# An attention layer on eight cores: the keys' bf16 parts are copied from SBUF to SBUF, not through DRAM

## The edit

For the keys' parts 0 and 1, the stores to DRAM and the broadcasting loads from it are gone. In their place `spread_keys` issues one DMA from `parts` to `kr` for each term and head half: 64 partitions x 512 keys of bf16, 64 KB, the same form as the copies of part 2 before. SyncE issues 16 of them (part 0 and part 1 of key half 0, part 0 of key half 1), ahead of the loads of `qz`, and ScalarE issues 4 (part 1 of key half 1). TensorE's wait counts the ten copies of a key half.

```diff
-        def store_keys(eng, p, n):
+        def spread_keys(eng, p, n, loaded):
             eng.wait_ge(part_ready[p], n + 2)
-            eng.dma_start(k_parts[p, n].rearrange("e (a t) -> (e a) t", a=PAIRS), parts[:, p, CUTS[n + 1]]
-                          ).then_inc(k_stored[p][n], 16)
-
-        def load_keys(eng, p, n):
-
-            eng.wait_ge(k_stored[p][n], 16)
-            terms = K_TERMS[p].stop - K_TERMS[p].start
-            for h in range(2):
-                src = k_parts[p, n, DK * h:DK * (h + 1), :]
-                eng.dma_start(kr[term_rows(h, K_TERMS[p]), n, :, :].rearrange("p a t -> p (a t)"),
-                              src.unsqueeze(0).broadcast_to([terms] + list(src.shape))).then_inc(k_loaded[n], 16)
...
+            for term in range(K_TERMS[p].start, K_TERMS[p].stop):
+                for h in range(2):
+                    rows = kr[term_rows(h, slice(term, term + 1)), n, :, :]
+                    eng.dma_start(rows.rearrange("p a t -> p (a t)"), parts[HALF * h:HALF * (h + 1), p, CUTS[n + 1]]
+                                  ).then_inc(loaded[n], 16)
...
             store_queries(sp, 0)
-            store_keys(sp, 0, 0)
+            sp.wait_ge(rows_set, 1)
+            spread_keys(sp, 0, 0, k_loaded)
             store_queries(sp, 1)
-            store_keys(sp, 1, 0)
+            spread_keys(sp, 1, 0, k_loaded)
             store_queries(sp, 2)
-            sp.wait_ge(rows_set, 1)
-            load_keys(sp, 0, 0)
+            spread_keys(sp, 0, 1, k_loaded)
             for p in range(NP):
                 sp.wait_ge(q_stored[p], 16)
             sp.wait_ge(qz_zero, 1)
             for h in range(2):
                 sp.dma_start(qz[term_rows(h, slice(0, TERMS)), h, :, :].rearrange("p a t -> p (a t)"),
                              q_terms.rearrange("i (h d a) t -> h i d (a t)", h=2, d=DK)[h]).then_inc(q_loaded, 16)
-            load_keys(sp, 1, 0)
-            load_keys(sp, 0, 1)
-            load_keys(sp, 1, 1)
...
             cut_part(0, 2)
-            store_keys(act, 0, 1)
             cut_part(1, 2)
-            store_keys(act, 1, 1)
+            act.wait_ge(rows_set, 1)
+            spread_keys(act, 1, 1, k_loaded)
...
-                pe.wait_ge(k_loaded[n], 32 * 2)
+                pe.wait_ge(k_loaded[n], K_COPIES * 16)
```

More of the change, by code:

```diff
@@ L48 @@
 ROWS = TERMS * DK
+K_COPIES = 2 * K_TERMS[NP - 2].stop
 HALF = 64
@@ L172, in sem @@
             return ctx.enter_context(nc.semaphore(name))
-        k_parts = nc.dram_tensor("k_parts", (NP - 1, 2, 2 * DK, PAIRS * S // 2), bf16, kind="Internal").ap()
         q_terms = nc.dram_tensor("q_terms", (TERMS, 128, SQ), bf16, kind="Internal").ap()
@@ L265, in layer_kernel @@
         rest_ready = sem("rest_ready")
-        k_stored = [[sem(f"k_stored{p}_{n}") for n in range(2)] for p in range(NP - 1)]
         q_stored = [sem(f"q_stored{p}") for p in range(NP)]
@@ L448, in _ @@
             take_rest(2)
-            load_low_keys(pool, 0)
+            spread_keys(pool, 2, 0, k_low_loaded)
             take_low(2)
-            load_low_keys(pool, 1)
+            spread_keys(pool, 2, 1, k_low_loaded)
             pool.wait_ge(f_loaded, 64)
```

## What the kernel has to compute

```python
def _L0_attn_ref(x, WQ, WK, WV, WO):          # x is the layer-normed input, 2 x 1024 x 128
    Q, K, V = (heads(WQ), heads(WK), heads(WV))   # 16 heads of 8
    score = jnp.einsum('bhqd,bhkd->bhqk', Q, K) / jnp.sqrt(jnp.asarray(D_K, x.dtype))
    score = score + mask                          # causal
    score = score - jnp.max(score, axis=-1, keepdims=True)
    score = jnp.exp(score)
    score = score / jnp.sum(score, axis=-1, keepdims=True)
    out = jnp.einsum('bhqk,bhkd->bhqd', score, V)
    ...
    return out @ WO

xn = _layernorm(x, axis=-1)
x = x + _L0_attn_ref(xn, WQ, WK, WV, WO) + _L0_ffn_ref(xn, kernel, input_scale, kernel_scale, bias)
```

## Where the time went without the edit

| | |
|---|---|
| Time, median of 3 runs | 89.37 us (89.37 to 89.63) |
| Span of the profiled execution (slowest core, core 3) | 87.0 us |
| TensorE busy with matmuls | 58.4 us (67%) |
| VectorE busy | 40.2 us (46%) |
| ScalarE busy | 35.0 us (40%) |
| GpSimd busy | 31.9 us (37%) |
| Chain that ended last, by engine | DMA 38%, TensorE 34%, ScalarE 10% |
| DMA moved in all | 4.33 MB, mean 50 GB/s |

### Profiler output for the unedited kernel

One profiled execution on the slowest core, in us unless ns is written; L12 is line 12 of the kernel. 1 busy time (PEld: TensorE's weight loads), 2 busy tenths in 40 slices (PEclk: granted clock), 3 DMA queues, 4 the chain that ended last, 5 costly groups with the idle time before them and its releaser, 6 DMA issues.

```text
span 87.0 us, 2211 instructions; the slowest of 8 cores (83.9 to 87.0 us)
## 1 busy us (share of the span) xinstructions
PE 58.4 (67%) x774; PEld 30.4 (35%) x774; DVE 40.2 (46%) x122; ACT 35.0 (40%) x53; POOL 31.9 (37%) x50
## 2 busy tenths in 40 slices
PE   2990588899994000038600499999999999899360
PEld 1320244344783000022100144354555565565140
DVE  2673956448763000009600068497698767003220
ACT  0331198582005000005130031475867589898120
POOL 5930733489770037779878720000000003000000
PEclk9999975999999995555555555599999999999965
DMA  0681500444453211111111000000000000000001
GB/s 0 182 194 47 121 0 1 138 134 104 132 132 114 83 77 79 79 56 60 53 53 45 4 0 0 8 0 0 8 0 0 8 0 8 4 8 0 0 0 60
DMA packets 4778, 4.33 MB, mean 50 GB/s; under 512 B 992, under 2 KB 4448, under 8 KB 4608
## 3 DMA queue, kind: packets, MB, share of 16 engines
q1 hardware_dynamic: 3184, 3.02, 11.1%
q10 hardware_dynamic: 1392, 0.92, 4.0%
q0 software_dynamic: 192, 0.26, 1.1%
HBM read 2.89 MB, written 1.05 MB: 45 GB/s over the span
## 4 chain that ended last, share of the span: by engine, by line
DMA 38%; PE 34%; ACT 10%; POOL 5%; issue 5%; DVE 4%; SPq 1%; ACTq 0%; DVEq 0%; POOLq 0%
DMA kr<-k_parts 20%; PE ps L839 11%; DMA k_parts<-parts 11%; PE ps L771 9%; DMA xs<-xk 8%; PE ps L820 6%; POOL rest L437 4%; PE ps L775 4%; ACT probs L535 3%; ACT parts L496 3%; ACT L508 1%; DVE xn L306 1%; POOL parts L441 1%; PE ps L798 1%; PE ps L882 1%
## 5 line engine op out<-in xcount | busy, mean ns | idle before, releaser
L620 DVE TENSOR_REDUCE half_max<-ps 128x1 f32<-128x512 f32 (+2 forms) x40 | 22.0, 580 | 27.1 <-PE ps L771 14.0
L771 PE MATMUL ps<-kr,qz 128*32 128x512 bf16 (+3 forms) x144 | 12.7, 409 | 18.0 <-DMA kr<-k_parts 17.6
L535 ACT ACTIVATE probs<-ps 128x1024 f32<-128x1024 f32 (+1 forms) x20 | 18.2, 938 | 15.9 <-PE ps L826 15.7
L839 PE MATMUL ps<-probs,vr 128*32 128x256 f32 (+7 forms) x256 | 12.0, 301 | 0.0
L771 PEld LDWEIGHTS ps<-kr,qz 128*32 128x32 bf16 x144 | 3.7, 102 | 21.5 <-issue 20.5
L546 ACT ACTIVATE qz<-ps 3x512 bf16<-3x512 f32 x7 | 4.1, 588 | 12.6 <-PE ps L787 12.5
L765 PE MATMUL ps<-qk,q_first 128*128 128x512 f32 (+3 forms) x24 | 8.7, 498 | 0.7 <-DVE q_first L601 0.7
L461 POOL TENSOR_TENSOR dense_bias<-dense,bias_sb 128x256 bf16<-128x256 bf16 x1 | 0.7, 669 | 22.2 <-DVE dense L666 22.2
L820 PE MATMUL ps<-qz,kr 64*128 64x256 bf16 (+7 forms) x128 | 8.2, 238 | 0.4 <-ACT probs L535 0.2
L693 PE MATMUL ps<-idle 128*128 128x512 bf16 x14 | 4.8, 518 | 1.6 <-DVE idle L556 1.6
L775 PE MATMUL ps<-mask,strip_eye 128*128 128x128 bf16 x32 | 5.7, 242 | 0.0
(11 more groups left out here) (79 smaller groups left out, 76.7 us busy)
## 6 DMA issues: line engine op xcount, KB each, us to landing
kr<-k_parts SPq DMA_DIRECT2D x4, 192.0 KB
kr<-k_parts SPq DMA_DIRECT2D x4, 128.0 KB
qz<-q_terms SPq DMA_DIRECT2D x2, 192.0 KB
xs<-xk ACTq DMA_DIRECT2D x1, 256.0 KB, 4.2
xs<-xk SPq DMA_DIRECT2D x1, 256.0 KB, 6.6
k_parts<-parts SPq DMA_DIRECT2D x2, 128.0 KB, 1.9
k_parts<-parts ACTq DMA_DIRECT2D x2, 128.0 KB, 5.8
kr<-parts POOLq DMA_DIRECT2D x4, 64.0 KB, 5.1
```

Of the source, the lines that this page charges most:

```text
L535: act.activation(probs[:, n % P_RING, :].rearrange("p (b c) -> p b c", b=2)[:, :, 0:used], ps_scores[:, n % S_RING, :, 0:used], ACT.Exp, s ...
L620: last = dve.tensor_reduce(flat[:, at:at + 1], bank[:, col:col + 128 * tiles], AX.X, ALU.max, negate=True)
L771: last = pe.matmul(bank[STRIP * n:STRIP * (n + 1), col:col + tiles * 128], qz[:, h, pair, STRIP * s:STRIP * (s + 1)], tile_keys(pair, firs ...
L839: last = pe.matmul(ps_out[32 * j:32 * j + 32, STRIP * t:SQ], vr[:, t, VC * (J * g + j):VC * (J * g + j) + VW], probs[:, n % P_RING, at:at ...
```

## Forecast, written ahead of the run

The prediction took the kernel to be bound by the DMAs that fill kr, with TensorE waiting. It summed 8.4 (first wait) + 6.2 (second wait) + 1 (clock) = 15.6 us saved, giving 73.8 us, range 71 to 78.5.

## Timing with the edit

The kernel now needs 8.6% less time.

The changed kernel takes 82.28 us (median of 4 runs, 81.39 to 83.51) against 89.37 us (88.14 to 89.63) for the kernel before in the same job. The ratio is 0.914, with a 95% interval of 0.904 to 0.925. The prediction of 73.8 us (71 to 78.5) had the direction right and the size wrong: 7.1 us were gained where 15.6 were forecast.

A forecast was written before the change was run, and what follows sets the result against it.

The forecast's parts named there:

- The forecast counted 6.2 us for this: TensorE's second wait, for key half 1 until 49.0 us: claimed to go entirely, saving 6.2 us.
- It had half 1 there by 34 us at the latest: Key half 1's copies: claimed there when TensorE resumes at 30 us or within the next 4 us.
- The forecast's reading of the old loads: Broadcasting loads filling kr: said to use few engines at a time, slow without filling the machine, DMA engines 18 to 27% busy.
- The forecast gave about 1 us for a shorter spell at the lower clock: TensorE's clock, at 0.50 until 56.5 us: a shorter break gives back about 1 us, some dip probably remaining.
- TensorE resumes at 30 where it resumed at 38.4, 8.4 us sooner: TensorE's first wait, for key half 0: what it needs lands at about 30 us, saving 8.4 us.
- not 0.4, which I had taken from a store of another form: Issue time per copy, estimated at 0.4 us from a store's 0.32; 16 copies and 3 query stores until about 24.
- The forecast let them follow at once: The two loads of qz, 1.87 us together, follow the copies and query stores and are issued by 26 us.
- 4 to 5 had been assumed: Landing time in us after the issues end by 26, putting the last of half 0's needs at about 30.
- The way to the other side that the prediction named: Twenty small copies queue at well over 1.5 us each, qz loads come after 39 us: nothing gained, about 90 us; slower 0.03.

## Afterwards

### Why the direction was right and the size wrong

The changed kernel took 82.28 us against 89.37 before; 73.8 had been forecast. TensorE needs keys and queries in new tiles (`kr` and `qz`) for its second group of row maxima. Before, it waited for key half 0 until 38.4 us and, after 4.3 us of work, for half 1 until 49.0 us.

**The main cause of the gain: key half 1 no longer arrives late over loads that use few DMA engines.** Before, TensorE stopped a second time on every core, for 6.2 to 6.7 us; after, on none. With half 1 alone put back on its stores and broadcasting loads the kernel took 84.90 us, and the stop was back with 6.1 to 6.8 us. The forecast counted 6.2 us for this, and so much it was, but in part by luck. It had half 1 there by 34 us at the latest. With the queries' stores and loads left out of the changed kernel, TensorE was at work on half 0 by 29.0 us on every core and did wait for half 1, 3.0 to 3.9 us, until 33.9 to 36.1 us. In the changed kernel the late queries hide this. Had TensorE resumed at 30 us and worked for 3.4 to 4.3 us, a wait of 0 to 2.7 us would have been left; that is an estimate from these runs.

**What helped was the form of the DMA, not that DRAM is left out.** With the keys still going through DRAM, but one plain load for each term in place of one broadcasting load for several, the kernel took 79.02 us: no second stop, and 3.3 us less than with the copies by the medians. Nor is it the number of loads: with the eight loads of before, led by 24 or 16 rows because the broadcast was moved into the stores, the kernel took 80.15 us, and only one core stopped again, for 0.97 us. The forecast's reading of the old loads, that they use few engines at a time, held. In the trace of before, the DMA engines' busy share was 0.18 while TensorE waited from 32.6 to 38.4 us, and 0.10 in the second wait (the last but one figure of this window):

```profile
42.70:49.00 6.30, 0.06 (x6) 0.05 (x4) 0.24 (x1) 1.02 (x1) 5.39 (x7) 0.50 0.10 40
```

With one load a term it was 0.51 to 0.57 from 24 to 36 us, and with 24 or 16 rows leading each load 0.94 to 1.01 from 20 to 28 us. The Trainium skill, page "DMA: Bandwidth & Descriptors", section "Why a DMA increments its semaphore by 16 and not by 1", states that a DMA is split over the largest number of engines up to 16 that divides the leading dimension of both its sides. By it the broadcasting loads, led by 3 or 2 terms, have 3 or 2 of 16 engines (0.19 or 0.13), and the 8-row loads and copies have 8 (0.50). The shares of the loads come near this; those of the copies, 0.56 to 0.67 from 24 to 32 us, lie above it, and it is not shown what else is in them beside GpSimd's copies and the query stores. No trace here names the engines of one DMA, but the counts of small packets in the last section fit the rule.

**The clock.** The forecast gave about 1 us for a shorter spell at the lower clock. From TensorE's first product on the new keys to the end, the slowest core took 8.0 us less, of which the second wait is 6.2; the rest, 1.8 us, is what I put down to the clock. Granted 0.50 in the wait, it was back at 1.00 by 48 us; before, it averaged 0.52 from 49 to 56.5 us. TensorE was busy 56.3 us in place of 58.4 for the same 774 products. This share was not isolated by a run.

**The step that failed: "TensorE resumes at 30 where it resumed at 38.4, 8.4 us sooner".** On the slowest core it resumed at 39.1 us, 0.7 us later than before. The copies of half 0 were not what it waited for: with the queries' stores and loads left out and the copies unchanged, half 0 was there by 29.0 us at the latest and the kernel took 74.79 us. It waited for the queries, whose DMAs stand on SyncE's queue between and behind the copies. Two terms of that step were too small on the slowest core:

- A copy took 0.71 us to issue, not 0.4, which I had taken from a store of another form. Over 16 copies that is 5.0 us. The trace of before had a nearer measure, GpSimd's copies of the same form, 0.57 to 0.69 us each (the second column is the time of two):

```profile
20.68 1.37 POOL L340 DMA_DIRECT2D kr<-parts  x2
23.81 1.14 POOL L340 DMA_DIRECT2D kr<-parts  x2 [0.57 <-POOL parts L441]
```

- The loads of `qz` wait for the last query store to land. The forecast let them follow at once. The store took 8.4 us to land, 1.6 before, and SyncE stood still for 3.9 us.

The two make 8.9 us, against the 9.1 us between the forecast resume (30) and the real one (39.1). The time to land was sized rightly there: from the end of the loads' issue (34.4 us) it was 4.6 us, and 4 to 5 had been assumed (which from 26 us makes 30 to 31; the forecast took 30). On the other cores SyncE stood still for less, from 1.1 us on, and the loads took up to 7.0 us to land.

With those query DMAs moved to ScalarE's queue and the copies kept, TensorE resumed at 32.0 to 34.0 us and the kernel took 77.94 us, 4.3 us less than the changed one. With the queries ahead of the copies on the one queue it took 80.92 us: a key copy came last then, and TensorE resumed at 33.6 to 37.9 us. So about 4.3 us of the missing 8.5 us of time (82.28 less 73.8) were the place of the queries in the order of issue. Another 3.2 us went when the queries had no DMAs at all (74.79 us). Part of that will be the work of copies and queries on the same engines: sent among the copies, the loads of `qz` took 11.7 us from issue to the products that need them, and 6.2 us in the changed kernel, sent 3.9 us behind the last copy. How large this part is was not separated.

The Trainium skill, same page, section "Issuing engines are not separate DMA queues", says that DMAs from all issuing engines run on the same 16 engines and interleave, and that a second issuer saves sequencer time only, which is usually small. The 11.7 us agree with the first part. As to the second, the time at the sequencer was not small here: the 16 copies took 11.4 us to issue, and on ScalarE's queue the loads of `qz` were issued at 22.1 in place of 32.9 us.

**The range** ended at 78.5 us. The way to the other side that the prediction named had the loads of `qz` late behind 16 copies, and that was what happened. Its price was too high: over 1.5 us a copy and loads after 39 us, where 0.71 us a copy and a wait for the last store gave 32.9 us. It should have been priced in the likeliest case, since the issue order was in the diff.

**Still open:** how much of the copies' limit (100 GB/s at a share of 0.64 from 24 to 28 us, with no query DMAs about) is the number of engines and how much the 1 KB pieces. The loads of one term each, led by 8 rows too but in rows of 8 KB, ran at 115 GB/s at a share of 0.57. Giving the loads more engines raised the rate to 201 to 247 GB/s, but that run also stored 0.77 MB more, took 80.15 us and resumed no sooner.

### What to carry to other kernels

When a wait ends on a DMA while the DMA share is far below 1, look at the leading dimension of its access pattern before blaming the route. A broadcast over 2 or 3 copies in front made these loads slow; splitting it off gave 11% (79.02 against 89.31 us), and moving it into the stores 10% (80.15 against 89.35 us). When many small DMAs replace few large ones, write down the issue time of each from a row of the same form, and follow every other DMA on that queue, above all one whose landing is waited for before the next can be issued. The wait that you remove shows who is next in line; list everything that the instruction waits for, here keys and queries, and price each.

### What the runs showed that I had not expected

- A 64 KB store of the queries, issued among the copies, took 8.4 us to land on the slowest core and 5.8 us on core 3; issued ahead of them, 1.5 us; on ScalarE's queue beside them, 3.3 us.
- The number of engines that a DMA uses can be read from the count of small packets. Packets under 512 B were 992 before, 1132 with one load a term, 1068 with the copies, 1148 with the terms written out in the stores, 1030 with half 1 alone put back on its old way, and 1008 with the queries' DMAs left out of the changed kernel. Suppose that each DMA adds one such packet for every engine it uses: 3 or 2 for a broadcasting load, 8 for a copy or a one-term load, 12 or 16 for a load led by 24 or 16 rows, 16 for a store, 6 for a load of `qz`, which six terms lead. Then all five differences come out exactly; with one load a term it is 20 x 8 less 4 x 3 and 4 x 2, the 140 found. This is worked out from the counts, not seen DMA by DMA.
- Bytes copied from SBUF to SBUF in 1 KB pieces kept the engines busier than bytes loaded from DRAM in 8 KB rows: on the slowest cores 100 GB/s at a share of 0.64 against 115 GB/s at 0.57 from 24 to 28 us, which is 156 against 202 GB/s for a full share. Some other DMAs are in both stretches, so this is a hint.
- The time to issue a copy varied, and not with the load on the DMA engines. On the slowest core the first six took 4.80 us on SyncE, the next four 2.69 and the last six 3.89, though the DMA share was 0.20 from 16 to 20 us and 0.67 from 24 to 28 us.
